# Four-layer graph attention on Trainium2: first-layer scores in quarter-array products, second-layer projections stacked by DMA

## The chip, the cores and the metric
The kernel runs on all 8 cores of one Trainium2 chip, each with one of the 8 batches; the cores do not talk to each other. The metric is device microseconds of the slowest core. The engines are called PE (TensorE), DVE (VectorE), ACT (ScalarE), POOL (GpSimd) and SP (SyncE, which here only issues DMAs).

## The reference, cut to what matters
x is 8 x 1024 x 128 in fp32, adj a 1024 x 1024 matrix of 0 and 1. Four attention layers follow each other, each with a residual and a layer norm. Only the first two matter here.

```python
def layer0(x):          # per head h of 4, 32 wide; keys in 8 chunks of 128
    s = clip(q @ k.T / sqrt(32), -10, 10); s = where(adj == 0, -10, s)
    ctx = sum over chunks j of softmax(s[:, chunk j]) @ v[chunk j]
    return layernorm_affine(ctx @ Wo.T + bo + x)
def layer1(x):
    s = q @ k.T / sqrt(32); s = where(adj == 0, -inf, s)
    return softmax(s) @ v @ wo.T + bo
x = layernorm(x + layer0(x)); x = layernorm(x + layer1(x)); ...
```

## The kernel before
The order of every engine is written out by hand, with semaphores between them. "Half c" is one half (512) of the 1024 nodes.

**First layer.** Keys stand on the partitions of a score tile, 512 queries along it. There are 16 blocks n: half c of the queries (8 blocks each) by chunk j of the keys. Q and K are kept as a high part that TensorE's fp32r format holds and a low remainder, so that products are exact enough. The projections of two heads are stacked in pairs: `wide0` holds each head's weights twice, so 64 partitions hold a head's key as high and low, and the query comes once as high and once as low. `project_pair` (PE, L860), `pair_high` (ACT, L562) and `pair_low` (DVE, L1234) make the eight pair steps, `pair` (L893) the products: per pair g four matmuls with 64 rows, two heads at a time on the two halves of the array. Then DVE clips two heads at once (`clip`, L1364), ACT takes exponentials (`exp0`, L646), PE contexts (`contexts0`, L903) and sums over keys (`sums0`, L911) as four column groups of 32, ACT logarithm and reciprocal (L653, L656), DVE normalises (L1378), and POOL adds the chunk into `cT` (L502). PE has two banks for contexts, one for sums. A context is contracted with Wo by `contract` into `by_blocks` (L801, L805), and DVE adds the residual (`add_x`, L1324), takes moments (L1313, L1316), centres, scales (L1342, L1350) and norms (L1335).

**Between the layers.** `project_head` (L872) projects each head of the second layer three times into 96 rows (`STACK1` says which copy of q and k is high or low), `head_high` (ACT, L572) and `head_low` (DVE, L1245) split it. Eight such steps belong to the first half, eight to the second: the four keys of the second half come before and during the first units, its four queries at the units of `LATE1`. The mask of the second layer is made by DVE from `adj_n` (L1443).

**Second layer.** 32 units n (8 query blocks by 4 heads): scores (L982), a maximum with the mask (L1453), exponential (L711), transposes (L992), copies (L688, L1460), contexts (L1002). At unit 24 and 25 the residual and norm of the first half stand in the same queues; its rstd is made by POOL:

```python
for j in range(BLOCKS):                       # POOL
    pool.wait_ge(s_mask1, j + 1)
    pool.tensor_scalar(adj_n[:, j, :], ...)   # L523
...                                           # L526, L529, L533
power(2, "", 0)                               # L491, L494
```

POOL comes to this after eight loads of `mask_t` (L520), issued once all clips of the first layer are done.

## Time and profile before

| what | us |
|---|---|
| median of 3 runs | 360.76 (360.37 to 361.02) |
| profiled execution, its own time | 361.76 |
| its span, slowest core (core 2) | 360.0 |
| spans of the eight cores | 354.7 (core 1) to 360.0 |
| busy in the span: PE / DVE / ACT / POOL | 297.0 / 277.9 / 220.2 / 122.8 |
| first layer's last clip ends | 83.3 |
| second layer's first score starts | 110.55 |
| third layer's first norm starts | 177.05 |

The profile is of the slowest core; its span runs from the first to the last instruction, and 1.8 us of the execution lie outside it. Times of rows are counted from the span's start. A row "x4" merges four instructions; an fp32 matmul counts as two. The DMA-issuing queues are SPq, ACTq and POOLq.

### The profile page before, as it was taken

The numbers are of one execution on the slowest core, as the hardware profiler recorded it, in microseconds if no ns is written. First come the engines' busy times: TensorE is split into PE (matmuls) and PEld (weight loads), VectorE is DVE, ScalarE is ACT, GpSimd is POOL, SyncE is SP. The second block draws the span as 40 slices with busy tenths as digits, with TensorE's granted clock in tenths as the row PEclk, the third lists the DMA queues.
The fourth block names the chain that finished last, engine by engine and source line by source line (L and its number), as shares of the span: only waits on it lengthen the run. The fifth ranks groups of instructions, "written<-read, shape, count | busy, mean of one in ns | idle before, by whom it ended". The sixth has DMA issues, their size and how long they took to land.

```text
span 360.0 us, 5893 instructions; the slowest of 8 cores (354.7 to 360.0 us)
## 1 busy us (share of the span) xinstructions
PE 297.0 (83%) x2062; PEld 152.4 (42%) x2062; DVE 277.9 (77%) x637; ACT 220.2 (61%) x359; POOL 122.8 (34%) x121
## 2 busy tenths in 40 slices
PE   3779999868827799999899669995888789899950
PEld 1323223313211557777677536993432222333320
DVE  3887999994895689999984856268928988877656
ACT  2447888866525488887584217643196678788521
POOL 2820454634629999999110001000000900001100
PEclk9969999989967999999999658999599999999995
DMA  5870345100580000000000000000024030100001
GB/s 111 136 141 10 58 64 92 24 0 3 83 150 0 0 3 2 3 2 2 0 2 3 2 0 1 2 0 5 2 53 125 1 119 1 58 2 0 1 0 58
DMA packets 10994, 11.87 MB, mean 33 GB/s; under 512 B 4403, under 2 KB 6963, under 8 KB 10966
## 3 DMA queue, kind: packets, MB, share of 16 engines
q0 software_dynamic: 3456, 6.29, 11.1%
q1 hardware_dynamic: 7078, 5.01, 5.2%
q10 hardware_dynamic: 432, 0.20, 0.3%
q8 instruction: 16, 0.26, 0.3%
q14 instruction: 12, 0.10, 0.1%
HBM read 17.19 MB, written 0.59 MB: 49 GB/s over the span
## 4 chain that ended last, share of the span: by engine, by line
PE 58%; DVE 20%; issue 10%; ACT 7%; DMA 3%; DVEq 0%; ACTq 0%; SPq 0%
PE ps L992 7%; PE ps L982 5%; PE ps L893 5%; PE ps L1124 5%; PE ps L1002 4%; PE ps L1113 4%; PE ps L903 4%; PE ps L911 3%; PE ps L872 3%; PE ps L1078 3%; PE ps L1093 3%; DVE vf L1290 2%; DVE arena L1364 2%; DVE bns L1313 2%; PE ps L824 2%
## 5 line engine op out<-in xcount | busy, mean ns | idle before, releaser
L742 ACT ACTIVATE arena<-mask_n,cols 128x512 f32<-128x512 f32 x38 | 27.2, 721 | 25.4 <-DVE mask_n L1539 25.4
L1453 DVE CUSTOM_DVE_ANT_0 arena<-ps,mask_n 128x1024 f32<-128x1024 f32 x32 | 39.0, 1217 | 3.4 <-PE ps L982 3.2
L711 ACT ACTIVATE arena<-arena,shmx 128x1024 f32<-128x1024 f32 x32 | 36.8, 1148 | 6.5 <-DVE shmx L1453 5.8
L1364 DVE SCALAR_TENSOR_TENSOR arena<-ps,mask_t 128x1024 f32<-128x1024 f32 x32 | 38.2, 1214 | 0.4 <-PE ps L893 0.3
L1078 PE MATMUL ps<-mask_t,ident_b 128*128 128x512 bf16 x80 | 31.4, 393 | 8.5 <-ACT ps L729 8.5
L646 ACT ACTIVATE arena<-arena 128x1024 f32<-128x1024 f32 x32 | 32.3, 1046 | 6.5 <-DVE arena L1364 6.4
L992 PE MATMUL ps<-ident,arena 128*128 128x128 f32 x256 | 33.7, 274 | 0.3 <-ACT arena L688 0.3
L1124 PE MATMUL ps<-arena,v 128*33 128x512 f32 x128 | 33.5, 604 | 0.0
L523 POOL TENSOR_SCALAR adj_n<-adj_n 128x1024 bf16<-128x1024 bf16 x8 | 29.4, 3673 | 10.1 <-DVE mask_n L1443 9.5
L1290 DVE CUSTOM_DVE_ANT_0 vf<-qs,adj_n 128x1024 bf16<-128x1024 f32 x24 | 29.1, 1224 | 4.0 <-DMA qs<-row_d 3.0
L992 PEld LDWEIGHTS ps<-ident,arena 128*128 128x128 f32 x256 | 29.2, 140 | 5.9 <-issue 2.1
L502 POOL TENSOR_TENSOR cT<-cT,arena 128x512 f32<-128x512 f32 x14 | 17.9, 1275 | 39.7 <-DVE arena L1378 39.7
L893 PE MATMUL ps<-qs,k 64*128 64x512 f32 x128 | 25.1, 472 | 7.1 <-DVE arena L1364 4.9
L526 POOL TENSOR_SCALAR mask_t<-mask_t 128x1024 bf16<-128x1024 bf16 x8 | 29.0, 3630 | 0.6
L982 PE MATMUL ps<-ks,qs 96*128 96x512 f32 x64 | 23.7, 452 | 5.4 <-DVE ks L1245 3.3
L742 ACT ACTIVATE arena<-ps,cols 128x512 f32<-128x512 f32 x42 | 27.9, 668 | 0.0
L1093 PE MATMUL ps<-rowst,sel 128*128 128x512 f32 x48 | 27.4, 599 | 0.0
L1460 DVE COPY arena<-ps 128x512 f32<-128x512 f32 x32 | 22.0, 688 | 6.8 <-PE ps L992 6.6
L688 ACT ACTIVATE arena<-ps 128x512 f32<-128x512 f32 x32 | 19.0, 595 | 12.5 <-PE ps L992 12.2
L1539 DVE SCALAR_TENSOR_TENSOR mask_n<-ks,cols,ps 128x512 f32<-128x512 f32 x25 | 18.3, 744 | 10.5 <-PE ps L1093 7.0
L1078 PEld LDWEIGHTS ps<-mask_t,ident_b 128*128 128x128 bf16 x80 | 8.3, 104 | 39.2 <-ACT ps L729 16.0
L893 PEld LDWEIGHTS ps<-qs,k 64*128 64x128 f32 x128 | 10.3, 198 | 32.5 <-DVE arena L1364 18.7
(156 smaller groups left out, 589.1 us busy)
## 6 DMA issues: line engine op xcount, KB each, us to landing
mask_t<-in_adj_t POOLq DMA_DIRECT2D x16, 256.0 KB, 7.9
adj_n<-in_adj_n POOLq DMA_DIRECT2D x8, 256.0 KB, 3.6
qs<-row_d SPq DMA_DIRECT2D x3, 512.0 KB, 6.1
ks<-row_d SPq DMA_DIRECT2D x3, 512.0 KB, 4.2
x<-in_x SPq DMA_DIRECT2D x2, 256.0 KB, 5.5
out<-x SPq DMA_DIRECT2D x2, 256.0 KB, 2.2
wts<-in_wts SPq DMA_DIRECT2D x1, 448.0 KB, 3.3
qs<-nshift SPq DMA_DIRECT2D x16, 0.5 KB, 2.0
```

Source lines behind the costliest of these rows:

```text
L646: act.activation(prob0[:, n % 3, 2 * g:2 * g + 2, :], arg0[:, (2 * n + g) % 3, :, :], ACT.Exp, scale=2.0 * CLIP).then_inc(s_exp0, 1)
L711: act.activation(prob1[:, n % RING1, :], prob1[:, n % RING1, :], ACT.Exp, scale=-1.0, bias=shmx[:, n % 4:n % 4 + 1], accum_out=den[:, n:n ...
L742: act.activation(prob[:, r, :], src, ACT.Exp, bias=bias).then_inc(s_exp[layer], 1)
L893: mm = pe.matmul(ps[:, 2 * g + r, :], k0[rows, g, j * P:(j + 1) * P], qs[rows, 2 * low + g, cut(c)], start=low == 0, stop=low == 1)
L982: mm = pe.matmul(ps[:, 2 * (n % 2) + k, :], qs[0:3 * D, h, i * P:(i + 1) * P], ks[0:3 * D, h, cut(k)], start=True, stop=True)
L992: mm = pe.transpose(ps[:, 4 + k, m * P:(m + 1) * P], prob1[:, n % RING1, j * P:(j + 1) * P], ident[:, :])
L1078: pe.matmul(bank, ident_b[:, :], mask_t[:, j, cut(c)], start=opens, stop=False, skip_group_check=True)
L1093: pe.matmul(ps[:, r, :], sel[:, :], rows_of[layer][n][:, cut(c)], start=False, stop=True, skip_group_check=True).then_inc(s_score[layer], 1)
L1124: pe.matmul(ps[ODD * k:ODD * k + W3, 6 + c, :], v3[:, n, j + k, :], prob[:, (s + k) % DEEP, :], start=j == 0, stop=j == BLOCKS - 2, skip_g ...
L1290: dve.tensor_tensor_reduce(junk[:, maxima[layer][0] % 2, 0:terms.shape[1]], terms, mask, 1.0, LOWEST, ALU.add, ALU.max, accum_out=to).then ...
L1364: dve.scalar_tensor_tensor(arg0[:, (2 * n + g) % 3, :, :], ps[:, 2 * g:2 * g + 2, :], -0.5, mask_t[:, j, cut(c)].unsqueeze(1).to_broadcast ...
L1453: dve.tensor_tensor_reduce(prob1[:, n % RING1, :], pf[:, 2 * (n % 2) * HALF:(2 * (n % 2) + 2) * HALF], mask_n[:, i, :], 1.0, -LEAST, ALU.a ...
```

## The change
- **Projections of the first layer** are made once for all four heads (`project_step`, `step_high`, `step_low`: four steps in place of eight): row group h of 32 partitions is head h. High and low parts lie in different tiles.
- **Scores of the first layer** (`scores0`): three products (high x high, high x low, low x high) for each of four heads, twelve matmuls of 32 rows, each head on its own row group and bank. The banks of a block are two of three slots of two (`slot0`), so sums and contexts have one bank each (7 and 6); the first has to wait for the logarithm, the second for the normalisation before it. Sums come before contexts.
- **Other work of the first layer** moves: fold copies, small weights, the first half's residual, and seven of eight masks of the second layer into DVE's queue between blocks.
- **The last chunk** is no longer added by POOL: `contract(1, 1)` takes it from `chunk` in four more products.
- **Second layer's projections**: keys and queries of the first half and queries of the second are projected once, full (`project_flat`), split into `flat`, and copied from there by SP into the 96-row stacks, 12 copies of 32 x 512 values for each of the three. Keys of the second half stay as they were. POOL waits for the first 24 copies before it loads `mask_t` again.

```diff
-LATE1 = (4, 6, 8, 12)
+FLAT1 = ((0, "k"), (0, "q"), (1, "q"))
+LATE1 = 4
...
-PAIR_STEPS = ((0, "k", 0), (0, "q", 0), (0, "k", 1), (0, "q", 1), (1, "k", 0), (1, "k", 1), (1, "q", 0), (1, "q", 1))
-
-LATE0 = {1: 4, 2: 5, 4: 6, 5: 7}
-VALUES0_AT = 3
+STEPS0 = ((0, "k"), (0, "q"), (1, "k"), (1, "q"))
+PRODUCTS0 = ((0, 0), (0, 1), (1, 0))
+SLOTS0 = 3
+
+LATE0 = {1: 2, 3: 3}
+VALUES0_AT = 2
+WEIGHTS_AT = BLOCKS + 1
+CONTRACT_AT = BLOCKS + 3
+FOLD_AT = IB
+MASKS_AT = {QUADS - 1: (0, 4), QUADS: (4, 7)}
+TURN_AT = BLOCKS + 7
...
-        arena = sb("arena", [P, 14464])
+        flat = sb("flat", [P, 2, 2, HALF], F32R)
+        arena = sb("arena", [P, 13312])
...
+        def slot0(n, g):
+            return (2 * n + g) % SLOTS0
+
...
+            for f, (c, name) in enumerate(FLAT1):
+                to = ks if name == "k" else qs
+                for low in range(2):
+
+                    sp.wait_ge((s_flat_lo if low else s_flat_hi), f + 1)
+                    for h in range(H):
+                        for r, stack in enumerate(STACK1):
+                            if stack["qk".index(name)] == low:
+                                sp.dma_start(to[D * r:D * r + D, h, cut(c)].bitcast(F32),
+                                             flat[D * h:D * h + D, f % 2, low, :].bitcast(F32)).then_inc(s_stacked[f], 16)
...
-                if j:
+                if j and n + 1 < QUADS:
                     pool.wait_ge(s_norm0, n + 1)
                     need(pool, s_acc0, acc_done(c, j - 1))
                     pool.tensor_tensor(cT[:, cut(c)], cT[:, cut(c)], chunk[:, n % 2, :], ALU.add).then_inc(s_acc0, 1)
...
             pool.wait_ge(s_clip, 2 * QUADS)
+            pool.wait_ge(s_stacked[1], 16 * H * len(STACK1))
             for j in range(BLOCKS):
...
+            def project_step(e):
+
+                c, name = STEPS0[e]
+                pe.matmul(ps[:, step_bank(e), :], wts[:, weights(0, name), :], xT[:, cut(c)], start=True, stop=True
                           ).then_inc(s_pr_ps, 1)
 
...
+            def project_flat(f):
+
+                c, name = FLAT1[f]
                 pe.wait_ge(s_ev["xT"], ev("xT", 1, c))
-
-                before = [k for k in range(e) if head_bank(k) == head_bank(e)]
-                if before:
...
+            def scores0(n):
                 c, j = n // BLOCKS, n % BLOCKS
 
-                if n in (IB, BLOCKS):
-                    pe.wait_ge(s_pr_lo, pair_at(1, "k" if n == IB else "q", g) + 1)
-
-                need(pe, s_clip, 2 * n + g - 1)
-                for low in range(2):
-                    for r in range(2):
-                        rows = slice(2 * D * r, 2 * D * r + 2 * D)
-                        mm = pe.matmul(ps[:, 2 * g + r, :], k0[rows, g, j * P:(j + 1) * P], qs[rows, 2 * low + g, cut(c)],
-                                       start=low == 0, stop=low == 1)
-                mm.then_inc(s_pair, 1)
+                need(pe, s_clip, 2 * n - 1)
+                for low_k, low_q in PRODUCTS0:
+                    for h in range(H):
+                        rows = slice(D * h, D * h + D)
+                        mm = pe.matmul(ps[:, 2 * slot0(n, h // 2) + h % 2, :], k0[rows, low_k, j * P:(j + 1) * P],
+                                       qs[rows, 2 + low_q, cut(c)], start=(low_k, low_q) == PRODUCTS0[0],
+                                       stop=(low_k, low_q) == PRODUCTS0[-1])
+                mm.then_inc(s_score0, 1)
+
+            def sums0(n):
+
+                need(pe, s_log, n)
+                pe.wait_ge(s_exp0, 2 * n + 2)
+                for h in range(H):
+                    mm = pe.matmul(ps[D * h:D * h + D, 7, :], ones_f[:, :], prob0[:, n % 3, h, :],
+                                   start=True, stop=True, skip_group_check=True)
+                mm.then_inc(s_den0, 1)
 
             def contexts0(n):
 
-                pe.wait_ge(s_exp0, 2 * n + 2)
-
-                need(pe, s_norm0, n - 1)
+                need(pe, s_norm0, n)
                 for h in range(H):
-                    mm = pe.matmul(ps[D * h:D * h + D, 4 + n % 2, :], vf[0][:, n % BLOCKS, D * h:D * h + D],
+                    mm = pe.matmul(ps[D * h:D * h + D, 6, :], vf[0][:, n % BLOCKS, D * h:D * h + D],
...
-            def by_blocks(bank, lhs, c, rhs, bias, done):
+            def by_blocks(bank, lhs, c, rhs, bias, done, rest=None):
 
                 if bias is not None:
                     pe.matmul(ps[:, bank, :].rearrange("p (t f) -> p t f", f=F), ones_b[0:65, :],
@@ -803,16 +818,23 @@
                               skip_group_check=True)
                 for k, it in enumerate(blocks(c)):
                     mm = pe.matmul(ps[:, bank, k * P:(k + 1) * P], lhs[:, it * P:(it + 1) * P], rhs,
-                                   start=bias is None, stop=True, skip_group_check=True)
+                                   start=bias is None, stop=rest is None, skip_group_check=True)
+                if rest is not None:
+
+                    pe.wait_ge(s_norm0, QUADS)
+                    for k in range(IB):
+                        mm = pe.matmul(ps[:, bank, k * P:(k + 1) * P], rest[:, k * P:(k + 1) * P], rhs,
+                                       start=False, stop=True, skip_group_check=True)
                 mm.then_inc(done, 1)
 
             def contract(stage, c):
                 if stage == 1:
 
-                    pe.wait_ge(s_acc0, acc_done(c, BLOCKS - 1))
+                    pe.wait_ge(s_acc0, acc_done(c, BLOCKS - 1 - c))
                 else:
                     pe.wait_ge(s_norm1, IB * (c + 1))
-                by_blocks(bank_of(stage, c, "y"), cT, c, wts[:, weights(stage, "y"), :], 2 * stage - 1, s_ev["y_ps"])
+                by_blocks(bank_of(stage, c, "y"), cT, c, wts[:, weights(stage, "y"), :], 2 * stage - 1, s_ev["y_ps"],
+                          chunk[:, (QUADS - 1) % 2, :] if (stage, c) == (1, 1) else None)
...
+            pe.wait_ge(s_log, QUADS)
             project(1, 0)
 
             pe.wait_ge(s_clip, 2 * QUADS)
-            for e in range(3):
-                project_head(e)
+            for f in range(2):
+                project_flat(f)
             contract(1, 1)
-            for e in range(3, 8):
-                project_head(e)
             turn_x(1, 1)
 
             pe.wait_ge(s_ev["v"], ev("v", 1, 0))
-            project_head(8)
-            project_head(9)
+            project_head(0)
+            project_head(1)
...
+            def mask1(a, b):
+                dve.wait_ge(s_an, 16 * BLOCKS)
+                for j in range(a, b):
+                    dve.tensor_scalar(mask_n[:, j, :], adj_n[:, j, :], 0.0, BIG, ALU.is_equal, ALU.mult).then_inc(s_mask1, 1)
+
...
             values01(1, 0)
-            for e in range(2):
-                head_low(e)
+            for f in range(2):
+                flat_low(f)
             add_x(1, 1)
             statistics(1, 0, "0", 1)
             centred(1)
-            for e in range(2, 5):
-                head_low(e)
             scaled(1)
             statistics(1, 1, "", 1)
-            for e in range(5, 8):
-                head_low(e)
+            mask1(7, 8)
             norm(1, X[1], 1, "xn", 1)
 
-            dve.wait_ge(s_an, 16 * BLOCKS)
-            for j in range(BLOCKS):
-                dve.tensor_scalar(mask_n[:, j, :], adj_n[:, j, :], 0.0, BIG, ALU.is_equal, ALU.mult).then_inc(s_mask1, 1)
-            head_low(8)
+            head_low(0)
```

How the order of instructions changes, on VectorE between the layers. `w` is the residual sum, `ks`, `qs` the stacks, `flat` the new tile. Before:
```order
L1250 COPY vf<-ps 128x512
L1245 SCALAR_TENSOR_TENSOR ks<-ps,bcol,ks 32x512
L1245 SCALAR_TENSOR_TENSOR qs<-ps,bcol,qs 32x512
L1324 TENSOR_TENSOR w<-ps,x 128x512
L1313 BN_STATS bns<-w 128x6 x4
L1316 BN_AGGR mv<-bns 128x2 x4
L1342 SCALAR_TENSOR_TENSOR w<-w,mv,gb 128x128 x4
L1245 SCALAR_TENSOR_TENSOR ks<-ps,bcol,ks 32x512
L1245 SCALAR_TENSOR_TENSOR qs<-ps,bcol,qs 32x512
L1245 SCALAR_TENSOR_TENSOR ks<-ps,bcol,ks 32x512
L1350 SCALAR_TENSOR_TENSOR w<-w,rstd,vf 128x128 x4
```
The same place now, to the norm:
```order
L1277 COPY vf<-ps 128x512
L1265 SCALAR_TENSOR_TENSOR flat<-ps,bcol,flat 128x512 x2
L1351 TENSOR_TENSOR w<-ps,x 128x512
L1340 BN_STATS bns<-w 128x6 x4
L1343 BN_AGGR mv<-bns 128x2 x4
L1369 SCALAR_TENSOR_TENSOR w<-w,mv,gb 128x128 x4
L1377 SCALAR_TENSOR_TENSOR w<-w,rstd,vf 128x128 x4
L1340 BN_STATS bns<-w 128x6 x4
L1343 BN_AGGR mv<-bns 128x2 x4
L1411 TENSOR_SCALAR mask_n<-adj_n 128x1024
L1362 TENSOR_SCALAR x<-w,mv,rstd 128x128 x4
```
Low parts no longer stand inside the norm, and one mask does. On PE, from the last block's scores to the second layer, before:
```order
L903 MATMUL ps<-arena,vf 32x512 x4
L911 MATMUL ps<-arena,ones_f 32x512 x4
L801 MATMUL ps<-bias,ones_b 128x512
L805 MATMUL ps<-wts,xT 128x128 x4
L872 MATMUL ps<-xT,wts 32x512 x9
L801 MATMUL ps<-bias,ones_b 128x512
L805 MATMUL ps<-wts,cT 128x128 x4
L872 MATMUL ps<-xT,wts 32x512 x15
L795 MATMUL ps<-ident,x 128x128 x4
L872 MATMUL ps<-xT,wts 32x512 x6
L982 MATMUL ps<-ks,qs 128x512 x2
```
And now:
```order
L918 MATMUL ps<-arena,ones_f 32x512 x4
L926 MATMUL ps<-arena,vf 32x512 x4
L816 MATMUL ps<-bias,ones_b 128x512
L820 MATMUL ps<-wts,xT 128x128 x4
L882 MATMUL ps<-xT,wts 128x512 x2
L816 MATMUL ps<-bias,ones_b 128x512
L820 MATMUL ps<-wts,cT 128x128 x4
L826 MATMUL ps<-wts,arena 128x128 x4
L810 MATMUL ps<-ident,x 128x128 x4
L889 MATMUL ps<-xT,wts 32x512 x6
L1011 MATMUL ps<-ks,qs 128x512 x2
```
Two full projections stand where 24 column-group products stood, and four products of `chunk` (in `arena`) follow the contraction.

## Rows read from the trace of the kernel before
**Rows 1.** The chain that ended last, by engine, from the page.
```profile
PE 58%; DVE 20%; issue 10%; ACT 7%; DMA 3%; DVEq 0%; ACTq 0%; SPq 0%
```
**Rows 2.** Timeline, PE, 58 to 66: start, duration, engine, line, tile, shapes, count.
```profile
61.36 0.73 PE L893 MATMUL ps<-qs,k 64*128 64x512 f32 x4
62.03 1.07 PE L911 MATMUL ps<-arena,ones_f 128*32 128x512 f32 x8
63.02 0.73 PE L893 MATMUL ps<-qs,k 64*128 64x512 f32 x4
...
64.68 0.73 PE L893 MATMUL ps<-qs,k 64*128 64x512 f32 x4
```
**Rows 3.** Timeline, ACT, the same stretch; in brackets idle time and releaser.
```profile
63.16 0.60 ACT L653 ACTIVATE arena<-ps 128x512 f32<-128x512 f32 x1 [0.17 <-PE ps L911]
...
64.33 1.99 ACT L646 ACTIVATE arena<-arena 128x1024 f32<-128x1024 f32 x2
```
**Rows 4.** Timeline, DVE, the same stretch.
```profile
61.74 2.34 DVE L1364 SCALAR_TENSOR_TENSOR arena<-ps,mask_t 128x1024 f32<-128x1024 f32 x2
64.45 0.69 DVE L1378 TENSOR_TENSOR arena<-ps,arena 128x512 f32<-128x512 f32 x1 [0.37 <-ACT arena L656]
65.06 1.22 DVE L1364 SCALAR_TENSOR_TENSOR arena<-ps,mask_t 128x1024 f32<-128x1024 f32 x1
```
**Rows 5.** Timeline, 76 to 135, from the last clips to the second layer's first score.
```profile
80.86 2.46 DVE L1364 SCALAR_TENSOR_TENSOR arena<-ps,mask_t 128x1024 f32<-128x1024 f32 x2
...
93.53 0.69 DVE L1324 TENSOR_TENSOR w<-ps,x 128x512 f32<-128x512 f32 x1 [0.53 <-PE ps L805]
...
103.92 1.11 DVE L1335 TENSOR_SCALAR x<-w,mv,rstd 128x128 f32<-128x128 f32 x4
105.07 3.61 DVE L1443 TENSOR_SCALAR mask_n<-adj_n 128x1024 bf16<-128x1024 bf16 x8
...
110.55 1.22 PE L982 MATMUL ps<-ks,qs 96*128 96x512 f32 x2
```
**Rows 6.** Timeline, POOL, 90 to 360.
```profile
91.71 4.36 POOL L520 DMA_DIRECT2D mask_t<-in_adj_t  x8
105.59 29.94 POOL L523 TENSOR_SCALAR adj_n<-adj_n 128x1024 bf16<-128x1024 bf16 x8 [9.51 <-DVE mask_n L1443]
...
167.18 3.13 POOL L533 TENSOR_TENSOR mask_t<-mask_t,anti 128x128 bf16<-128x128 bf16 x8
175.35 0.23 POOL L491 TENSOR_SCALAR rstd<-mv 128x4 f32<-128x4 f32 x1 [5.04 <-DVE mv L1316]
```
**Rows 7.** Timeline, DVE, 155 to 215: the third layer's first norm.
```profile
177.05 1.11 DVE L1335 TENSOR_SCALAR x<-w,mv,rstd 128x128 f32<-128x128 f32 x4
```
**Rows 8.** Timeline of core 1, 74 to 108: its last two clips.
```profile
78.06 2.34 DVE L1364 SCALAR_TENSOR_TENSOR arena<-ps,mask_t 128x1024 f32<-128x1024 f32 x2
```
**Rows 9.** Timeline, 0 to 45: first low part of a key pair, first clip.
```profile
9.91 1.52 DVE L1234 SCALAR_TENSOR_TENSOR k<-ps,bcol,k 32x512 fp32r<-32x512 f32 x2 [2.26 <-ACT k L562]
...
15.69 1.23 DVE L1364 SCALAR_TENSOR_TENSOR arena<-ps,mask_t 128x1024 f32<-128x1024 f32 x1
```
**Rows 10.** Chain that ended last, in order of time, 134 to 140: start, length, what.
```profile
133.65 0.85 PE ps L872 x6
...
136.84 0.66 PE ps L982 x2
```
**Rows 11.** SP: two stores issued; then the shift copies' issue times and landing.
```profile
263.80 0.60 SPq L421 DMA_DIRECT2D row_d<-arena  x2
...
L437 SPq DMA_DIRECT2D qs<-nshift x16: 469/601/603, 277.8 to 326.1; - x16
...
DMA to landing us min/median/max: 1.9/2.0/2.6
```
**Rows 12.** Busy time by engine (count), granted clock, DMA share, GB/s, two stretches.
```profile
20.00:30.00 10.00, 9.37 (x36) 2.65 (x40) 6.56 (x9) 5.08 (x9) 0.39 (x3) 0.66 0.46 110
104.00:112.00 8.00, 6.13 (x21) 2.07 (x24) 5.46 (x14) 1.96 (x3) 6.33 (x2) 0.50 0.30 56
```

More of the change, by code:

```diff
@@ L72 @@
 ELU3 = 15
-ROOTS1 = (3, 6)
 W3 = D + 1
@@ L236, in build @@
         s_powers = sem("s_powers")
+        s_flat_ps = sem("s_flat_ps")
+        s_flat_hi = sem("s_flat_hi")
+        s_flat_lo = sem("s_flat_lo")
+        s_stacked = [sem(f"s_stacked{f}") for f in range(len(FLAT1))]
         s_head_ps = sem("s_head_ps")
@@ L916, in _ @@
-            pe.wait_ge(s_pr_lo, 2)
-            pair(0, 0)
-            pe.wait_ge(s_pr_lo, 4)
-            pair(0, 1)
             pe.wait_ge(s_bias_v, 8)
@@ new lines, in _ @@
+                    if n == VALUES0_AT:
+                        values01(0, 1)
+                    if n == WEIGHTS_AT:
+                        dve.wait_ge(s_const, 16 * 4)
+                        dve.tensor_scalar(wts[:, 4, :], wts[:, 4, :], -SCALE, None, ALU.mult).then_inc(s_fill, 1)
+                        dve.wait_ge(s_wa, 2)
+                        for k in range(2):
+                            m = 2 * HEADS[2 + k]
+                            dve.tensor_copy(aa[:, k, 0:m], ps[:, 7, 8 * k:8 * k + m]).then_inc(s_fill, 1)
@@ L1427, in _ @@
             values01(1, 0)
-            for e in range(2):
-                head_low(e)
+            for f in range(2):
+                flat_low(f)
             add_x(1, 1)
```

321 lines of the change are left out of this document (153 added, 168 removed).

## The prediction
> **What bounds the kernel now.** I read the chain of waits first: PE holds 58% of it, VectorE 20%, ScalarE 7%, DMA 3% [rows 1]. So PE's work in the first two layers counts, if nothing stands close behind it. The timeline of a settled step of the first layer shows what does. PE repeats after 3.32 us (61.36 to 64.68): four score matmuls 0.67, four sums 0.99, and four scores and four contexts 1.66 together [rows 2]. In the same step ScalarE has a logarithm and a reciprocal, 1.17, and two exponentials, 1.99: 3.2 us with its waits [rows 3], and VectorE two clips 2.34 and a normalisation 0.61, 2.95 us [rows 4]. (Where I can I take differences of starts, since ends overlap.) ScalarE is thus 0.1 us behind PE.
>
> Two further views matter. The last clip starts at 80.86 as the second of a pair and ends at 83.32, the second layer's first score comes at 110.55 [rows 5]: 27.2 us in which PE and VectorE wait for each other. And GpSimd, seemingly idle, has one block from 105.59 to 170.31 and then waits 5.04 us for the moments that it must turn into rstd [rows 6]; VectorE uses that at 177.05 [rows 7]. That 5.04 us is all the room GpSimd has.
>
> The profiled core is the slowest of eight. Core 1 starts its last pair of clips at 78.06 and so ends them at 80.40, 2.9 us earlier, with the same program [rows 8]; its span is 354.7. Part of the difference is clock: core 2 was granted 0.66 from 20 to 30 us [rows 12]. The profiled execution took 361.76, 1.0 above the median of 360.76; I make the sum against 361.76 and carry the difference over.
>
> **The start and first layer.** Eight projections become four. On VectorE a key pair's low part took two instructions, 1.52 together [rows 9]; four pairs of those and four query parts of 0.76 make 9.1 us, now four of 0.76, 3.0 us. The key and query of the first half are ready at 12.0 (first low part begins at 9.91 and takes 0.76; the second query high ends 11.15 as now). Twelve matmuls later, at 13.2, the first clip starts, against 15.69 [rows 9]. Laid out instruction by instruction in the new order with these durations, blocks 0 to 3 take 18.7 us: each holds, besides the two clips, a mask, a low part or a value copy, and PE waits for the previous logarithm before it reuses its one spare bank. The fifth block's clips start at 31.9.
>
> The settled step: twelve matmuls of a quarter array take the place of eight of a half. A half-array pair goes exactly as fast as one full matmul: four in 0.66 [rows 2], two 96-row ones in 0.66 [rows 10]. If four quarter arrays run side by side, the twelve cost 0.99, PE's step is 2.98, and ScalarE's 3.2 becomes the bound: only 0.1 us a step is gained, not the 0.34 that PE saves. No row shows four row groups at once. The other end is two at a time, 1.98 us, a step of 3.97. I take 0.99, since four column groups do go side by side (four fp32 sums in 0.99 [rows 2]).
> The Trainium skill (TensorE: Matmul & The Clock Gate, section Why this matters for your kernels) gives 3.07 times for four row tiles of 32 rows. By that page the twelve would take an estimated 1.29 and the step 3.28, about 1 us worse over the layer than the sum below.
>
> Moved into VectorE's queue are the fold copies and the small weights (0.86 and 1.07 us, in steps where VectorE is now near its bound), and, for steps 11 to 14, the same 6.9 us of layer norm as before. With them the last clip ends at 77.7. That is 5.6 before core 2's 83.32, but only 2.7 before core 1's 80.40; the rest is clock. The new PE is less busy, so I expect the slowest core to lose about as much to the clock as now, 2.5 us, and take **-3.1** (ends -5.6 and 0).
>
> **Between the layers, from the last clip's end.** Let it be 0. The exponentials end at 1.1, then come ln, sums, contexts of block 15 (behind the single context bank and three of the moved masks, 0.45 each: 8 in 3.61 [rows 5]), ended at 4.15; value projection to 5.35; two full projections of 0.92 to 7.2; contraction 1.24 and its four extra products 0.5 to 9.0. GpSimd's last addition of 1.28 is gone but was never alone: PE has those three jobs in front anyway, so I cost it at nothing. The residual add of the second half comes at 9.05, where it was 10.2 (93.53 - 83.32) [rows 5]. From it to the norm stood six low parts of 0.76 (three before the scaling, three before the norm); they are gone, with one mask and a wait of 0.65 for rstd. So the norm starts at 15.35 (was 20.6), and with the unchanged 6.63 to the first score (103.92 to 110.55 [rows 5]) that score comes at 22.0, was 27.2.
>
> **The 24 copies.** The first flat high part is ready at 7.0; then SP's queue issues 8, 4, 8 and 4 copies of 32 x 512 values. SP issued 8-row stores 0.30 us apart and one-row copies of scattered values 0.60 apart [rows 11]. A copy of 32 rows lies between; I take the middle, 0.45, so 10.8 us of issue, and 2.0 to land as the shift copies did [rows 11]: all landed at 19.8, ends 16.2 and 23.4. That is before 22.0, so the scores do not feel them. GpSimd does. It waits for these copies before it issues its eight mask loads (4.36 us) and the block of 64.7 us [rows 6]: rstd is then ready 19.8 + 4.4 + 64.7 + 1.5 = 90.4 after the last clip.
>
> **The second layer.** Four query heads of the second half (0.85 of PE in the chain [rows 10]) become one projection: three fewer, **-2.7** on PE, which bounds this loop. Without GpSimd VectorE would reach the norm at 22.0 + 66.5 (110.55 to 177.05) - 2.7 = 85.8. It finds rstd at 90.4: a stall of 4.6. GpSimd's slack of 5.04 has been spent: its block starts 24.2 after the last clip instead of 22.3, while everything it must keep up with comes 8 us sooner. Measured from the last clip, 93.7 becomes 90.4: **-3.3** in place of -7.9.
> The stall empties PE. After it stood still from 99.6 to 105.1 its clock was 0.50 from 104 to 112 [rows 12], the lower of its two levels, 1.2 GHz. At half clock PE needs 4.7 for a unit of 2.33; 5 us of it cost 2.5. Ends: 0 and 3.8 (half of 7.5 us). I take **+2.0**. From there on nothing differs.
>
> Sum: -3.1 - 3.3 + 2.0 = -4.4. Profiled execution 357.4, **median 356.4 us**.
>
> **Rivals.**
> 1. *GpSimd is in time.* Its wait ends early because the copies issue and land fast, or its block is shorter. It needs the copies landed by 15.2, and 24 issues in 6 us, 0.25 apart, where the fastest row has 0.30 [rows 11]. Then all 7.9 count and no clock is lost: -11.0, 349.8. Against: those rows. 12%.
> 2. *The copies are slow, and the kernel becomes slower.* Mechanism: one queue carries 24 copies whose last landing starts GpSimd's block, and later also the first score. Each further 0.1 us between copies adds 2.4. The gain of 4.4 is used up at 0.45 + 4.4 / 24 = 0.63 us apart, hardly above the 0.60 of the shift copies. At 0.8 apart: +4.0, 364.8. For it: nothing shows 1.5 MB moved from few partitions to few. Against: the shift copies touch 128 single values each, these 32 rows. 12% for above 0.63, 8% for near it (within 1.5 us of 360.8).
> 3. *The clock takes it.* With 3 us of PE in steps of up to 5.6 us, PE falls to half clock in blocks 11 to 15 on the slowest core, and again after the stall: +2.5 and +1.8, median 360.7. Core 2's 0.66 [rows 12] shows that a sparse stretch can do this. 10%.
> 4. *Four row groups do not run together.* Two at a time: PE's step 3.97, 0.65 more than now in some ten steps where PE binds, +6.5 in place of the 3.1: 366. Against: half arrays do exactly double. 5%.
>
> **How the numbers follow.** The forecast keeps 53%, its own range from its ends (copies 0.35 to 0.55 apart, clock 0 to 3.8, start 0 to -5.6 not all together) 353.5 to 359.5. About 0.2%, 0.7 us, is what a measurement of this kernel can tell from no change. Faster: forecast 53, rival 1 12, part of 3 and of the near case 9: 74%. Same: 9%. Slower: 17%, from rivals 2, 4 and the rest of 3. The range leaves out the best half of rival 1 and the slow end of 2 and 4: 350.5 to 361.8.
>
> **What would show it.** First clip near 13.2; clips of the fifth block near 31.9; settled step 3.2 with ScalarE, not PE, ending last, and twelve scores in 1.0. After the last clip: residual add at 9, first score at 22, SP's 24 issues some 0.45 apart. GpSimd's block starts at about 24 and afterwards does *not* wait for VectorE; VectorE waits for rstd some 4.6 us, and PE's clock drops behind it. Wrong if GpSimd still idles before rstd, if the first score waits for a copy, or if clips come a full 3.3 us apart.

## The result: slower, 365.9 us

The changed kernel took **365.92 us** (median of 4 runs, 365.49 to 367.37) beside 360.89 us for the kernel before on the same chip: 1.0149 times the time before, 95% interval 1.0117 to 1.0181, or 5.0 us more. Some executions of any of these kernels are several per cent slower than the rest: 360.89 and, below, 358.95, 355.92 and 355.55 are medians with one such execution among them (360.76, 358.87, 355.76 and 355.00 without it), and the ratios and intervals leave them out. The forecast was 356.4 us with a range up to 361.8, so both the sign and the range were missed. The profiled execution took 367.37 us, its slowest core (core 5) 365.6 us.

The page of the changed kernel, chain that ended last by engine:

```profile
PE 34%; POOL 19%; DVE 8%; issue 6%; ACT 5%; SPq 4%; DMA 1%; DVEq 0%; ACTq 0%; POOLq 0%
```

GpSimd had no share in the chain before [rows 1]; now it holds 19% of it, and SyncE's queue, which issues the stacking copies, 4%. The first thing to read is thus where GpSimd's block begins and what it ends in. Timeline of core 5, SyncE's queue:

```profile
90.15 7.42 SPq L431 DMA_DIRECT2D ks<-flat  x12
97.61 7.38 SPq L431 DMA_DIRECT2D qs<-flat  x12
```

and GpSimd, 82 to 190 us:

```profile
106.99 4.36 POOL L537 DMA_DIRECT2D mask_t<-in_adj_t  x8 [19.38 <-DMA qs<-flat]
111.42 29.62 POOL L540 TENSOR_SCALAR adj_n<-adj_n 128x1024 bf16<-128x1024 bf16 x8
141.12 29.58 POOL L543 TENSOR_SCALAR mask_t<-mask_t 128x1024 bf16<-128x1024 bf16 x8
170.76 1.93 POOL L546 COPY diag_t<-mask_t 128x128 bf16<-128x128 bf16 x8
172.68 3.11 POOL L550 TENSOR_TENSOR mask_t<-mask_t,anti 128x128 bf16<-128x128 bf16 x8
175.76 0.23 POOL L507 TENSOR_SCALAR rstd<-mv 128x4 f32<-128x4 f32 x1
176.07 1.04 POOL L510 TENSOR_TENSOR rstd<-rstd,expo 128x4 f32<-128x4 f32 x1
```

and VectorE and TensorE at the two places where they wait for it:

```profile
106.59 0.70 PE L1011 MATMUL ps<-ks,qs 96*128 96x512 f32 x2 [1.79 <-DMA qs<-flat]
...
177.15 1.11 DVE L1362 TENSOR_SCALAR x<-w,mv,rstd 128x128 f32<-128x128 f32 x4 [4.62 <-POOL rstd L510]
```

The 24 copies go out 0.62 us apart (14.8 us for 24) and have landed 24.5 us after the last clip (which ends at 82.53). GpSimd waited 19.38 us for them; its loads and its block follow without a gap, it finds the moments already there (no idle time before L507, where it had 5.04 us before [rows 6]), and VectorE stands for 4.62 us. What follows shows in the granted clock. Windows of core 5, per stretch the busy time of each engine with its count, then the clock, the DMA share and GB/s:

```profile
170.00:177.00 7.00, 2.96 (x32) 2.02 (x30) 2.46 (x9) 2.55 (x5) 6.85 (x19) 0.92 0.00 0
177.00:182.00 5.00, 3.53 (x13) 2.83 (x14) 4.29 (x10) 1.54 (x3) 0.11 (x1) 0.50 0.00 0
182.00:190.00 8.00, 8.00 (x91) 6.01 (x90) 5.22 (x11) 5.15 (x9) 0.00 (x0) 0.74 0.01 2
```

TensorE was busy 2.96 of 7 us, then ran at 0.50 of full speed, the lower of its two levels, and came back inside the third stretch. In the kernel before (core 2) the clock of these three stretches is 1.00.

The first layer tells a second story. Timeline of core 5, VectorE, 49 to 65 us (blocks 9 to 12):

```profile
49.49 1.21 DVE L1392 SCALAR_TENSOR_TENSOR arena<-ps,mask_t 128x1024 f32<-128x1024 f32 x1
50.62 0.40 DVE L1430 TENSOR_SCALAR wts<-wts 128x128 f32<-128x128 f32 x1
51.61 0.23 DVE L1434 COPY aa<-ps 128x2 f32<-128x2 f32 x2 [0.59 <-PE ps L955]
51.76 1.21 DVE L1392 SCALAR_TENSOR_TENSOR arena<-ps,mask_t 128x1024 f32<-128x1024 f32 x1
52.89 0.68 DVE L1406 TENSOR_TENSOR arena<-ps,arena 128x512 f32<-128x512 f32 x1
53.49 1.71 DVE L1447 COPY aaw<-aa 128x128 f32<-128x128 f32 x4
55.12 2.34 DVE L1392 SCALAR_TENSOR_TENSOR arena<-ps,mask_t 128x1024 f32<-128x1024 f32 x2
...
58.06 1.23 DVE L1392 SCALAR_TENSOR_TENSOR arena<-ps,mask_t 128x1024 f32<-128x1024 f32 x1
62.04 0.69 DVE L1351 TENSOR_TENSOR w<-ps,x 128x512 f32<-128x512 f32 x1 [2.76 <-PE ps L820]
62.77 1.22 DVE L1392 SCALAR_TENSOR_TENSOR arena<-ps,mask_t 128x1024 f32<-128x1024 f32 x1
...
64.51 1.21 DVE L1392 SCALAR_TENSOR_TENSOR arena<-ps,mask_t 128x1024 f32<-128x1024 f32 x1
```

and of the same core TensorE:

```profile
47.89 0.97 PE L908 MATMUL ps<-qs,k 32*128 32x512 f32 x12
...
56.38 1.63 PE L908 MATMUL ps<-qs,k 32*128 32x512 f32 x12 [1.69 <-DVE arena L1392]
57.95 1.94 PE L918 MATMUL ps<-arena,ones_f 128*32 128x512 f32 x8
```

Twelve scores of 32 rows take 0.97 us at full clock: the four row groups do run together. But block 9's first clip is at 49.49 and block 10's at 55.12, 5.6 us for a step that took 3.8 before (50.55 to 54.36 on core 0). The four copies of the small weights (`aaw`, L1447) take 1.71 us in the middle of it, against 0.63 before. TensorE gets nothing to do until a clip frees a score bank, and behind that the scores take 1.63 and the sums 1.94, about twice their time. Windows of core 5:

```profile
54.00:57.00 3.00, 1.31 (x16) 0.54 (x12) 3.00 (x4) 1.81 (x4) 2.02 (x3) 0.91 0.37 42
57.00:60.00 3.00, 3.00 (x24) 0.89 (x20) 2.28 (x3) 1.53 (x3) 0.00 (x0) 0.52 0.95 137
```

Cores 2 to 5 were granted 0.52 to 0.62 from 57 to 60 us, the other four 1.00. On those four the step from block 11 to block 12, in which the contraction lies, takes 4.9 to 5.0 us, on cores 2 to 5 6.4 to 6.6. (Before, that step took 3.3 us, but the contraction and its add lay in the next one, which took 6.4 and now takes 5.3. The four steps from block 11 to block 15 together took 19.1 us before and take 20.6 now where the clock is full.)

Means over the eight cores, taken from the timelines (us; "moments" are the starts of the two halves' moments at the third layer's norm):

| kernel | last clip ends | first score, after it | GpSimd's block, after it | moments 1 | moments 2 |
|---|---|---|---|---|---|
| before | 80.5 | 26.7 | 21.8 | 170.9 | 198.0 |
| changed | 81.4 | 24.2 | 29.1 | 168.9 | 202.7 |

From moments 1 to moments 2 every core of the kernel before takes 27.1 us, the cores of the changed one 31.5 to 34.9. At moments 2 the changed kernel is 4.7 us behind, nearly all of its 5.0. The last clip is the least certain column: over the six runs with the changed first layer and the four copies in it the mean is 80.9 to 81.6, over the three with the old first layer 80.3 to 81.2, so differences below about 1 us in it show nothing by themselves.

### The profile page after: what moved, and what is told of

Read it like the earlier page. It is cut to its first block, busy times and chain, and to the rows that moved or that the text cites. A ratio compares the mean times of both kernels' runs of the same rounds, so it can differ in the third digit from the quotient of the medians.

```text
span 365.6 us, 5874 instructions; the slowest of 8 cores (361.4 to 365.6 us)
## 1 busy us (share of the span) xinstructions
PE 288.0 (79%) x2060; PEld 154.8 (42%) x2060; DVE 269.3 (74%) x620; ACT 212.2 (58%) x345; POOL 120.4 (33%) x120
## 4 chain that ended last, share of the span: by engine, by line
PE 34%; POOL 19%; DVE 8%; issue 6%; ACT 5%; SPq 4%; DMA 1%; DVEq 0%; ACTq 0%; POOLq 0%
POOL adj_n L540 8%; POOL mask_t L543 8%; PE ps L1152 6%; PE ps L1106 4%; PE ps L1141 4%; PE ps L1121 4%; SPq L431 4%; PE ps L846 2%; PE ps L1021 2%; PE ps L1163 2%; PE ps L1031 2%; DVE vf L1317 2%; PE ps L868 2%; DVE x L1362 1%; ACT ps L744 1%
## 5 line engine op out<-in xcount | busy, mean ns | idle before, releaser
L757 ACT ACTIVATE arena<-mask_n,cols 128x512 f32<-128x512 f32 x38 | 27.2, 721 | 26.5 <-DVE mask_n L1569 26.4
L665 ACT ACTIVATE arena<-arena 128x1024 f32<-128x1024 f32 x32 | 33.3, 1051 | 15.3 <-DVE arena L1392 15.0
L1106 PE MATMUL ps<-mask_t,ident_b 128*128 128x512 bf16 x80 | 31.9, 399 | 7.4 <-ACT ps L744 7.4
L1021 PE MATMUL ps<-ident,arena 128*128 128x128 f32 x256 | 35.5, 283 | 0.3 <-ACT arena L703 0.3
L1152 PE MATMUL ps<-arena,v 128*33 128x512 f32 x128 | 34.4, 618 | 0.0
L1021 PEld LDWEIGHTS ps<-ident,arena 128*128 128x128 f32 x256 | 30.8, 146 | 6.8 <-issue 3.2
L1011 PE MATMUL ps<-ks,qs 96*128 96x512 f32 x64 | 25.2, 476 | 7.4 <-DVE shmx L1483 3.0
L540 POOL TENSOR_SCALAR adj_n<-adj_n 128x1024 bf16<-128x1024 bf16 x8 | 29.1, 3633 | 0.6
L518 POOL TENSOR_TENSOR cT<-cT,arena 128x512 f32<-128x512 f32 x13 | 16.8, 1296 | 35.8 <-DVE arena L1406 35.8
L703 ACT ACTIVATE arena<-ps 128x512 f32<-128x512 f32 x32 | 19.1, 596 | 16.2 <-PE ps L1021 16.0
L1121 PE MATMUL ps<-rowst,sel 128*128 128x512 f32 x48 | 28.2, 614 | 0.0
L908 PE MATMUL ps<-qs,k 32*128 32x512 f32 x192 | 17.2, 464 | 11.6 <-DVE arena L1392 11.4
L810 PE MATMUL ps<-ident,x 128*128 128x128 f32 x32 | 7.4, 375 | 23.0 <-DVE x L1362 17.9
```

Source lines behind the costliest of these rows:

```text
L540: pool.tensor_scalar(adj_n[:, j, :], adj_n[:, j, :], 0.0, -BIG, ALU.is_le, ALU.mult).then_inc(s_mask3, 1)
L665: act.activation(prob0[:, n % 3, 2 * g:2 * g + 2, :], arg0[:, (2 * n + g) % 3, :, :], ACT.Exp, scale=2.0 * CLIP).then_inc(s_exp0, 1)
L757: act.activation(prob[:, r, :], src, ACT.Exp, bias=bias).then_inc(s_exp[layer], 1)
L1021: mm = pe.transpose(ps[:, 4 + k, m * P:(m + 1) * P], prob1[:, n % RING1, j * P:(j + 1) * P], ident[:, :])
L1106: pe.matmul(bank, ident_b[:, :], mask_t[:, j, cut(c)], start=opens, stop=False, skip_group_check=True)
L1121: pe.matmul(ps[:, r, :], sel[:, :], rows_of[layer][n][:, cut(c)], start=False, stop=True, skip_group_check=True).then_inc(s_score[layer], 1)
```

## The experiments

Two theories stood at first. **A:** the wait of GpSimd for the 24 copies is the loss (stall and half clock). **B:** the loss is in the first layer. Each time is a median beside runs of the kernel before on the same chip (360.5 to 360.7 us); the interval is that of the ratio to it.

### GpSimd without the wait

```diff
             pool.wait_ge(s_clip, 2 * QUADS)
-            pool.wait_ge(s_stacked[1], 16 * H * len(STACK1))
```

> GpSimd no longer waits for the stacking copies before it loads the masks again; nothing else differs. Theory A (that wait is the loss: it moves the 65 us block of GpSimd, which VectorE then waits 4.6 us for, and the half clock behind costs 1.6 to 3 us): the block starts before 95 us, rstd is ready before VectorE asks, moments of the next half come 24.1 us after the norm as before, time 366 - 4.6 - 2.2 = 359. Theory B (the loss lies in the first layer and in the first score's wait for the copies): less than 1.5 us, 364.5 to 366. If the eight mask loads, now beside the copies, slow them, the first score comes later than 24.1 us after the last clip.

**361.99 us** (1.0024 to 1.0074). The stall is gone: moments 1 to 2 takes 27.1 us on every core, and GpSimd now idles 18.5 us before the moments on core 1. So the wait did cost the stall and the half clock. But 3 of the 7 us expected are missing, 362.0 in place of 359. Core 1, SyncE's queue, and GpSimd's first step of the rstd:

```profile
89.87 8.21 SPq L431 DMA_DIRECT2D ks<-flat  x12
98.12 7.46 SPq L431 DMA_DIRECT2D qs<-flat  x12
```
```profile
174.79 0.23 POOL L507 TENSOR_SCALAR rstd<-mv 128x4 f32<-128x4 f32 x1 [18.46 <-DVE mv L1342]
```

Beside the mask loads the key copies take a median of 6.9 us from issue to landing, where it was 2.0, and the issues of both are slower (0.65 us apart over the 24). The first score comes 26.3 us after the last clip in place of 24.2, as the last sentence of the expectation had allowed for; that is 2.1 of the 3 us.

### GpSimd's first four masks ahead of the wait

```diff
-            pool.wait_ge(s_stacked[1], 16 * H * len(STACK1))
-            for j in range(BLOCKS):
-                pool.dma_start(mask_t[:, j, :], t["adj_t"][j * P:(j + 1) * P, :]).then_inc(s_at_again, 16)
             for j in range(BLOCKS):
+                if j == 4:
+                    pool.wait_ge(s_stacked[1], 16 * H * len(STACK1))
+                    for k in range(BLOCKS):
+                        pool.dma_start(mask_t[:, k, :], t["adj_t"][k * P:(k + 1) * P, :]).then_inc(s_at_again, 16)
                 pool.wait_ge(s_mask1, j + 1)
```

> GpSimd turns the first four blocks of adj_n into masks before it waits for the copies and loads mask_t; the others follow. Theory A: the 65 us block starts at the last clip instead of 29 us behind it, no stall at the norm, 359; if the GpSimd work beside VectorE's masks and norms between the layers slows VectorE (its mask of 0.45 us took 0.62 beside GpSimd additions), the first score comes up to 2 us later than in the kernel without the wait: 359 to 361. Theory B: within 1 us of 366.

**358.80 us** (0.9925 to 0.9973), the 359 of theory A. The loads stay behind the copies, four of the sixteen long mask operations fill the wait (the block starts 5.2 us after the last clip), the first score comes at 24.2 as in the changed kernel, and there is no stall.

### Two queues

```diff
-            for f, (c, name) in enumerate(FLAT1):
-                to = ks if name == "k" else qs
...
+            stack_copies(sp, (0, 2))
...
             pool.wait_ge(s_clip, 2 * QUADS)
-            pool.wait_ge(s_stacked[1], 16 * H * len(STACK1))
+            stack_copies(pool, (1,))
```

`stack_copies` is the old loop as a function of the queue and of the steps.

> The 12 query copies of the first half go out from GpSimd's queue, which waited anyway, the 12 key copies stay on SyncE's. If the issue (0.62 us apart on one queue) is what the copies cost: both sets are issued by about 98.5 and landed by about 100.5 instead of 107, the first score no longer waits for them (1.8 us earlier), GpSimd's block starts some 6.5 us earlier, so the 4.6 us stall is gone and with it the half clock behind: 366 - 1.8 - 4.6 - 2 = 357.6 (356.5 to 359). If the transfers themselves are the limit (24 transfers share the DMA engines), they land as late as before and the time stays 365 to 366.

**357.52 us** (0.9897 to 0.9953): 8.4 us faster than the changed kernel by one edit, as expected to 0.1 us. Slowest core, SyncE's queue, then GpSimd:

```profile
90.30 7.68 SPq L420 DMA_DIRECT2D ks<-flat  x12
```
```profile
91.69 5.99 POOL L420 DMA_DIRECT2D qs<-flat  x12 [3.93 <-ACT flat L591]
97.67 4.29 POOL L542 DMA_DIRECT2D mask_t<-in_adj_t  x8
102.03 29.59 POOL L545 TENSOR_SCALAR adj_n<-adj_n 128x1024 bf16<-128x1024 bf16 x8
...
168.74 0.23 POOL L512 TENSOR_SCALAR rstd<-mv 128x4 f32<-128x4 f32 x1 [2.34 <-DVE mv L1348]
```

The 24 transfers land 2.0 us after their issue on one queue and a median of 2.5 to 2.8 us after it on two, so the issue on one queue was the larger price, not the transfer. The first score comes 22.7 us after the last clip, waits for no copy, and GpSimd's block starts at 19.4. That is 9.7 us earlier, not the 6.5 expected, and it is not issue alone: the edit also takes out GpSimd's wait for landing. Its loads start 15.0 us after the last clip in place of 24.5, of which some 7.5 us are issue and 2.0 are the landing; the two were not run apart. GpSimd idles again before rstd (2.34 us), and the clock from 170 to 190 us is 1.00.

### The first layer alone

The changed first layer and last chunk, with the sixteen head projections of the kernel before and no copies.

```diff
-            for f in range(2):
-                project_flat(f)
+            for e in range(3):
+                project_head(e)
             contract(1, 1)
+            for e in range(3, 8):
+                project_head(e)
             turn_x(1, 1)
...
-                if n == LATE1:
-                    flat_low(2)
+                if n in LATE1:
+                    head_low(12 + LATE1.index(n))
```

> The first layer and the last chunk as changed, the second layer's keys and queries projected head by head as before, no stacking copies. Theory A (copies and the wait for them are the loss; the first layer ends 1.2 us later than before at most): before + 1.2, 361 to 362.5, GpSimd waits for the moments again and not VectorE for rstd. Theory B (the first layer is the loss): 364 to 366. As forecast at first (first layer 3 us faster): 357.5.

**367.13 us** (1.0151 to 1.0212), slower than all three expectations, and no faster than the whole change, whose interval (1.0117 to 1.0181) overlaps with it. The last clip ends at 80.9, hardly later than before; yet the first score comes 31.1 us after it (before 26.7). Core 5, VectorE between the layers:

```profile
93.88 1.93 DVE L1347 SCALAR_TENSOR_TENSOR w<-w,mv,gb 128x128 f32<-128x128 f32 x4
...
98.18 1.87 DVE L1355 SCALAR_TENSOR_TENSOR w<-w,rstd,vf 128x128 f32<-128x128 f32 x4
...
104.08 2.53 DVE L1340 TENSOR_SCALAR x<-w,mv,rstd 128x128 f32<-128x128 f32 x4
```

These took 1.14, 1.14 and 1.11 us before; those beside them that read PSUM (0.75 for 32 x 512) or are moments (0.87) take what they took. GpSimd's block runs from 90.65 us here, because the masks it waits for are made in the first layer already. The Trainium skill (SBUF — State Buffer, section SBUF: two separate sides) says that GpSimd and VectorE share one pair of ports, that the one that starts first keeps it for its whole instruction while the other stands, and that VectorE needs the pair in its 2-port modes, and with two SBUF inputs beside a GpSimd operation that reads SBUF. These rows agree on which operations suffer, 2.9 us more in all. On how long, they do not. Of the same core, by line, shortest, median and longest in ns:

```profile
L1347 DVE SCALAR_TENSOR_TENSOR w<-w,mv,gb x8: 338/347/1141, 67.2 to 95.5; 128x128 f32<-128x128 f32 x8
L527 POOL TENSOR_SCALAR adj_n<-adj_n x8: 3627/3627/3646, 90.6 to 116.6; 128x1024 bf16<-128x1024 bf16 x8
```

One operation of the four took 1.14 us, just behind the start of a GpSimd mask of 3.63 us, and the next one took its usual 0.34 beside the same mask. The next run tests the cause.

### The same with GpSimd quiet

```diff
             pool.wait_ge(s_clip, 2 * QUADS)
+            pool.wait_ge(s_ev["xn"], ev("xn", 1, 1))
```

> d_first_layer_alone (367.1), with GpSimd's mask loads and its block held back until VectorE has ended the norm between the layers. Theory D (GpSimd's masks beside VectorE slow its work from SBUF to SBUF, norm 2.53 us against 1.11, scaling 1.86 against 1.14, so that the first score comes 31.1 us after the last clip instead of 25.8 to 27.3): first score at 28 to 28.5 after the last clip, time 364 to 365. Theory E (the first score is late because of the order of the masks and low parts): still 31 us, 366.5 to 367.5; holding GpSimd back could also bring a stall at rstd, then 368.

**363.19 us** (1.0043 to 1.0095), 0.8 below what theory D gave. Core 5, the same three operations:

```profile
94.60 1.14 DVE L1348 SCALAR_TENSOR_TENSOR w<-w,mv,gb 128x128 f32<-128x128 f32 x4
...
98.11 1.14 DVE L1356 SCALAR_TENSOR_TENSOR w<-w,rstd,vf 128x128 f32<-128x128 f32 x4
...
103.29 1.11 DVE L1341 TENSOR_SCALAR x<-w,mv,rstd 128x128 f32<-128x128 f32 x4
```

They are back at their old times, and the first score is at 28.2. Theory D holds, and the changed kernel's long wait of GpSimd did one good thing: it kept GpSimd out of VectorE's way there. The kernel is still slower than the kernel before, so the changed first layer and last chunk lose by themselves, about 2.5 us.

### Stacking alone

The first layer of the kernel before, with the projections and the copies of the change issued from two queues.

```diff
-            for e in range(3):
-                project_head(e)
+            for f in range(2):
+                project_flat(f)
             contract(1, 1)
-            for e in range(3, 8):
-                project_head(e)
             turn_x(1, 1)
...
+            stack_copies(sp, (0, 2))
...
             pool.wait_ge(s_clip, 2 * QUADS)
+            stack_copies(pool, (1,))
```

> The first layer as before (half-array pairs, two context banks, all eight masks behind the norm), with the second layer's keys and queries projected once and stacked by copies from the two queues. Theory A+B' (stacking is a gain as soon as it is issued from two queues, the four row groups of the first layer give nothing as they stand): first score 23.5 us after the last clip, 2.7 less on TensorE in the second layer, 360.6 - 3.5 - 2.7 = 354.4 (353 to 356), faster than two queues on the changed first layer (357.5). If the first layer's change is a gain of its own, this is slower than 357.5: 358 to 360.

**355.92 us** (0.9809 to 0.9881), at the edge of what was expected, and 1.6 us under two queues on the changed first layer. So at that point the changed first layer and last chunk cost 1.6 us instead of giving 3. Most of it does not lie before the last clip, which ends at 81.2 here and at 81.6 there: the first score comes 21.7 us after it here and 22.7 there. Which of the moved pieces costs that 1 us was not tested.

### The last chunk from its own buffer, on that

```diff
-                if j:
+                if j and n + 1 < QUADS:
                     pool.wait_ge(s_norm0, n + 1)
...
+                pe.wait_ge(s_norm0, QUADS)
+                for k in range(IB):
+                    mm = pe.matmul(ps[:, bank, k * P:(k + 1) * P], rest[:, k * P:(k + 1) * P], rhs,
+                                   start=False, stop=True, skip_group_check=True)
```

> g_stacks_alone (355.9) with the last chunk contracted from its own buffer, no last addition on GpSimd. As forecast (the addition was never alone, TensorE has other jobs in front): within 0.5 us of 355.9, residual add at most 0.3 us earlier after the last clip. If the addition was on the path: residual add 1 us earlier, 354.8.

**355.55 us** (0.9829 to 0.9886), 0.4 us from the version without it (0.9809 to 0.9881): not told apart from nothing, as forecast.

### The contraction in another bank

On top of two queues: in block 11's step, `contract(1, 0)` into bank 6 behind the sums, its add behind the normalisation.

```diff
                 if n >= 1:
                     sums0(n - 1)
+                if n == CONTRACT_AT:
+                    pe.wait_ge(s_norm0, n - 1)
+                    pe.wait_ge(s_bias, 8)
+                    contract(1, 0)
+                    pe.wait_ge(s_ev["y"], ev("y", 1, 0))
...
                     normalise0(n - 2)
+                if n == CONTRACT_AT:
+                    add_x(1, 0)
```

> On top of the two queues (357.5): the contraction of block 11's step goes to the contexts' bank, behind the sums instead of ahead of them, and the residual add behind the normalisation instead of between the two clips. Theory B' (the contraction in the bank of the sums holds the logarithm, and the add between the clips holds VectorE: 6.5 us from the clips of block 11 to those of block 12, 3.3 in the kernel before): that step shrinks by 1.5 to 3 us, the last clip comes that much earlier, time 355 to 356. Theory C (the first layer is at the pace of the clock and the gain is given back): last clip within 0.5 us, time 357 to 358.

**356.85 us** (0.9860 to 0.9913), last clip at 81.0 in place of 81.6, which is inside the spread of that mean. The step itself did not shrink (5.2 or 6.7 us as against 5.0 or 6.5): with the contexts' bank held, the contexts wait for the add instead. Theory B' fell in this form; whether 0.7 us was won stays open, since the intervals overlap.

With block 15's transposes moved there as well:

```diff
+                if n == TURN_AT:
+                    pe.wait_ge(s_norm0, n - 1)
+                    turn_x(1, 0)
+                    pe.wait_ge(s_ev["xT"], ev("xT", 1, 0))
```

> As e_contract_bank, and the transposes of block 15's step go to the contexts' bank too, their copy on ScalarE behind the two exponentials. The step to block 15's second clip shrinks from 5.0 towards 4.0 us: another 0.9, 354.5 to 355. If ScalarE's copy then delays the contexts of block 14 more than it frees, the time is that of e_contract_bank or up to 1 us more.

**358.95 us** (0.9916 to 0.9970), 2.1 us slower than without, where at most 1 was expected. The transposes wait 2.94 us for a normalisation, the last clip stays at 81.3, and the first score comes 24.1 after it in place of 22.7. Here choosing the other bank did not mend having one bank less.

### The small weights later

```diff
                 if n in MASKS_AT:
                     mask1(*MASKS_AT[n])
-                if n == WEIGHTS_AT:
-                    dve.wait_ge(s_fill, 5)
-                    for k in range(2):
-                        for kind in range(2):
-                            at = HEADS[2 + k] * kind
-                            dve.tensor_copy(aaw[:, k, kind, :], aa[:, k, at:at + 1].to_broadcast([P, P])).then_inc(s_aaw, 1)
...
             norm(1, X[1], 1, "xn", 1)
+            dve.wait_ge(s_fill, 5)
+            for k in range(2):
+                for kind in range(2):
+                    at = HEADS[2 + k] * kind
+                    dve.tensor_copy(aaw[:, k, kind, :], aa[:, k, at:at + 1].to_broadcast([P, P])).then_inc(s_aaw, 1)
             head_low(0)
```

> On top of the two queues (357.5): the four copies of the small weights (1.7 us of VectorE in block 9's step) go behind the norm between the layers. Theory F (that step, 5.6 to 5.9 us against 3.8 in the kernel before, leaves TensorE idle from 54 to 57 us and half of the cores then run at half clock from 57 to 60): the step shrinks to 4.0, the granted clock of 57 to 60 us is 1.0 on all cores, the last clip comes 1.7 to 3 us earlier; the copies cost nothing in the gap before the first score, where VectorE waits 4.7 us: 355 to 356. Theory C (what is gained there is given back at the contraction or to the clock): last clip within 0.7 us of two queues, 357 to 358.

**354.26 us** (0.9803 to 0.9849), 0.7 below the expected 355 to 356: 3.3 us faster than two queues by moving four small copies. It has the lowest median of all, but its interval overlaps with those of the two stacking versions on the old first layer, so whether the changed first layer gains anything once its slow step is gone stays open. Core 1 (the slowest), VectorE at the new place, then the windows of the old one:

```profile
96.94 0.69 DVE L1477 COPY aaw<-aa 128x128 f32<-128x128 f32 x4
```
```profile
54.00:57.00 3.00, 2.94 (x32) 0.85 (x30) 3.00 (x4) 2.97 (x5) 2.22 (x3) 1.00 0.24 14
57.00:60.00 3.00, 2.93 (x31) 1.58 (x23) 1.56 (x3) 2.40 (x4) 0.00 (x0) 1.00 0.92 156
```

TensorE is busy through both stretches, the granted clock from 57 to 60 us is 1.00 on all eight cores, block 9's step takes 4.0 us, the contraction's 5.1 everywhere, and the last clip ends at 78.8 instead of 81.6. The copies take 0.69 us there, while GpSimd issues loads, and 0.64 in the last run below, while it does nothing. In the changed kernel they ran beside its addition (L518, 53.66 to 54.97 on core 5). By line, shortest, median and longest of the four in ns:

```profile
L1447 DVE COPY aaw<-aa x4: 214/217/1304, 53.5 to 55.0; 128x128 f32<-128x128 f32 x4
```

One of the four took 1.30 us, as long as the addition, and the others 0.22; it is so on all eight cores.

With the edit of the contraction's other bank as well:

> e_contract_bank (356.9) with the same move. In e_contract_bank the step with the contraction stayed at 5.1 or 6.5 us. Theory F: the half clock behind block 9 is gone on every core, that step is 5.1 everywhere, last clip 79 or earlier, 354.5 to 355.5. Theory C: 356.5 to 357.5.

**355.12 us** (0.9833 to 0.9892), last clip at 78.9: no gain from the other bank can be seen.

### Does it add up

The changed kernel itself, one queue and the wait of GpSimd kept, with only those four copies moved (the edit above, nothing else).

> The changed kernel itself (365.9, all 24 copies on SyncE's queue, GpSimd waiting for them), with only the four copies of the small weights moved behind the norm. If the two losses are separate and add up (first layer 3.3 us, as from two queues to two queues with the move; copies, stall and half clock 8.4 us), it takes 365.9 - 3.3 = 362.6 and keeps the stall of 4.6 us at rstd and moments 27 instead of 24 us behind the norm. If an earlier last clip only makes the stall longer, it stays above 364.5; if the stall goes as well, it falls below 360.

**362.69 us** (1.0044 to 1.0100), expected 362.6. Last clip at 78.7, block of GpSimd still 29.1 us after it, moments 1 to 2 31.5 to 33.8 us. The two losses are separate, 3.2 and 8.4 us, and add within the noise: 365.9 - 3.2 - 8.4 = 354.3, which is the time of the version without either (354.26).

## Why the prediction was wrong, by its own steps

The sum was -3.1, -3.3 and +2.0. Means over the cores at the same three places (before against changed: last clip 80.5 and 81.4; norm with rstd 93.4 and 94.8 after it; from there to moments 2, 24.1 and 26.4):

| term | forecast | measured |
|---|---|---|
| last clip | -3.1 | +0.9 |
| from it to the norm at rstd | -3.3 | +1.4 |
| clock behind the stall | +2.0 | +2.4 |
| sum | -4.4 | +4.7 |

The measured column is of one profiled execution of each kernel.

1. **The last clip: failed, by 4.0 us.** The first clip (13.2 forecast, 13.45 on core 5) and the fifth block (31.9; 32.3) came as laid out. The settled step was even shorter than forecast (2.86 us on core 5, whose clips start at 43.77, 46.63 and 49.49; up to 3.1 on others, in place of 3.2; ScalarE's exponentials repeated after 3.04), but only two or three steps ran so. What failed is the sentence that the small weights moved into VectorE's queue cost 1.07 us in steps near its bound. They took 2.3 us of VectorE (0.40, 0.23 and 1.71), since one copy stood beside GpSimd's addition; TensorE ran dry, and half of the cores then lost their clock. Moving the copies alone gave back 2.8 us of the last clip's 4.0 in the changed kernel and 2.9 on two queues (2.1 with the contraction in the other bank). The rest, about 1.2 us, fits the four steps from block 11 on, which hold the contraction, the layer norm and the transposes: 20.6 us at full clock, 19.1 before, where the prediction counted the same layer norm as before and had no price for a contraction, an add and transposes that hold the one spare bank. No run made those steps shorter than that, so this cause stays open.
2. **The copies: failed, 0.45 us apart forecast, 0.62 measured.** 0.17 us times 24 are 4.1 us; the rest of the shift from 19.8 to 24.5 is the start of the issue, 7.6 instead of 7.0 us after the last clip. This was rival 2's mechanism at about its own break-even of 0.63, and it had 20% between "above" and "near". By the prediction's own sum that alone gives some 360.5, about the time of the kernel before; the rest of the 365.9 has to come from the first layer. The row that it was nearest to was the shift copies' 0.60, and the middle of the range was taken instead. The size was a mistake of weighing, not of mechanism: GpSimd's wait, the block behind it without a gap and the stall at rstd came as described.
3. **The stall and the clock: right.** 4.6 us forecast and 4.62 measured on core 5, and 2.0 against 2.4 us for the clock. The stall agreed by luck in part: rstd was 4.2 us later after the last clip than forecast, and so was the norm that needs it, for reasons that the forecast did not have. The first score came at 24.1 on core 5 in place of 22.0, held 1.79 us by a copy, where "the scores do not feel them" was forecast; the other half is missing in the second layer (point 5).
4. **Four row groups: right, and the page's rule not.** By the Trainium skill (TensorE: Matmul & The Clock Gate, section Why this matters for your kernels) the twelve would have taken an estimated 1.29 us; they took 0.97. Rival 4 is out.
5. **GpSimd's last addition at nothing: right** by the run on the stacks alone (355.55 against 355.92). **Three projections fewer, -2.7: mis-sized.** From the first score to moments 1, ahead of the wait for rstd, the changed kernel takes 63.3 us and the kernel before 63.6, 0.4 less; with two queues it is 62.0, 1.7 less. In the changed kernel rstd sets the end, so this cost no time there.

## What to carry to other kernels

Many small copies on one queue were priced here by their issue, 0.62 us each on SyncE, and whoever waits for the last of them starts that much later: put the sets on two queues, or give the waiting engine work that does not need them. A small vector operation that moves into a full loop costs what it costs there, beside whatever runs on GpSimd, plus the clock if TensorE runs dry behind it; put it where the engine waits anyway. Before two changes are judged together, run each without the other: here the stacks on two queues alone gained 4.8 us, and with a first layer without its slow step the time was 354.3 us, where the change as made took 365.9.

## What was not expected of the hardware

- A four-operation group of VectorE from SBUF to SBUF (fp32, 128 x 128 each) took 1.11 to 1.14 us with GpSimd idle and 1.87 to 2.53 us beside GpSimd's bf16 masks; operations that read PSUM did not change (0.75 us for 32 x 512). The delay falls on single operations, 1.14 us in place of 0.34, and does not last as long as the mask of 3.63 us.
- The same 12 copies of 32 x 512 values were issued in 7.4 to 7.7 us by SyncE and in 6.0 us by GpSimd.
- Beside eight mask loads of 256 KB such copies took 6.9 us to land instead of 2.0.
- With the same program TensorE was busy for 1.31 of the 3 us from 54 to 57 on core 5 and for 1.30 on core 0; in the next 3 us core 5 was granted 0.52 and core 0 1.00.
